# Four skipped fallback paths moved from blocks of their own into the next stage's programs

## The diff under test

The four general paths (`general` twice, and the ones of layers 1 and 2) lose their own block and their `retire`. Each is now a set of functions, one per engine, called in the programs of the next stage's block: at the head, except where the text of the diff shows another place. Everything in them, the reset steps too, stands under `If(R > 1)`, with a last `If` in which the engines wait for the path's end. The tiles of the paths now live beside those of the next stage; two scratch tiles of layer 2 take the place of a gather tile. The first six loads of layer 0's ring are issued in that stage's own block. The edge stage of layer 2 no longer waits for its last stores of `dense_w3`; the SyncE program of the node stage does.

```diff
         def general(name, dense, decayed, degrees, load_first=None, sp_loaded=None):
-            with stage():
...
-                with nc.Block() as block:
-                    @block.gpsimd
-                    def _(pool):
-                        R = reg_general(pool)
...
-                    @block.sync
-                    def _(sp):
-                        if load_first:
-                            load_first(sp)
-                        R = reg_general(sp)
-                        with sp.If(R > 1):
...
-                    @block.vector
-                    def _(dve):
-                        ahead(dve, g_free, f_add, f_dev)
-                        R = reg_general(dve)
-                        round_reset(dve, reset)
-                        with dve.If(R > 1):
...
-                retire()
+            over = sem(f"{name}_over")
...
+            def dve_part(dve):
+                R = reg_general(dve)
+                with dve.If(R > 1):
+                    ahead(dve, g_free, f_add, f_dev)
+                    round_reset(dve, reset)
+                    dve.wait_ge(g_exp, 1)
...
+                with dve.If(R > 1), dve.Fori(0, R - 1) as r:
...
+                with dve.If(R > 1):
...
+                    dve.wait_ge(over, 1)
...
+            def pe_part(pe):
+                R = reg_general(pe)
+                with pe.If(R > 1), pe.Fori(0, R - 1) as r:
...
+                with pe.If(R > 1):
...
+                    pe.wait_ge(over, 1)
+
+            return pool_part, sp_part, act_part, dve_part, pe_part
...
-            general("gen_w", A_w, False, True, load_first, first_loaded)
+            g_pool, g_sp, g_act, g_dve, g_pe = general("gen_w", A_w, False, True, load_first, first_loaded)
...
             with nc.Block() as block:
+                @block.gpsimd
+                def _(pool):
+                    g_pool(pool)
+
                 @block.sync
                 def _(sp):
+                    load_first(sp)
+                    g_sp(sp)
                     for u in range(RING, 3 * len(parts)):
...
+                    g_pe(pe)
                     u = 0
                     for l in range(3):
...
+                    g_act(act)
                     for c, (c0, w) in enumerate(CHUNKS):
                         act.wait_ge(sp_pe, c + 1)
...
                 def _(dve):
+                    g_dve(dve)
                     dve.wait_ge(sp_act, NCH)
...
-                with nc.Block() as block:
...
-                        round_reset(dve, l1_reset)
-                        ahead(dve, *s_gp, *s_s, *s_add, *s_m)
-                        R = reg_general(dve)
...
-                retire()
...
             l1_n, l1_tr, l1_add = sem("l1_normed"), sem("l1_transposed"), sem("l1_residual")
             with nc.Block() as block:
...
                 @block.vector
                 def _(dve):
+                    s_dve(dve)
                     den = OACC[:, :, D:D + 1]
...
+                    s_pe(pe)
                     pe.wait_ge(l1_n, 3)
...
-                        sp.wait_ge(b_st[0], 16 * 13)
-                        sp.wait_ge(b_st[1], 16 * 12)
...
-                        V.tensor_copy(relc[:], rel[:]).then_inc(reset2, 1)
-                        V.tensor_copy(basef[:], base0[:]).then_inc(reset2, 1)
-                        dve.wait_ge(reset2, 2)
-                        V.memset(QW[:], 0.0).then_inc(q_clr, 1)
...
-                retire()
...
-            TMP, JUNK = sb("l2_tmpT", [P, NP]), sb("l2_spare", [P, NP])
+            TMP, JUNK = (G1KV.rearrange("p k t d -> p (k t d)")[:, i * NP:(i + 1) * NP] for i in range(2))
...
+                @block.sync
+                def _(sp):
+                    w_sp(sp)
+
+                    sp.wait_ge(b_st[0], 16 * 13)
+                    sp.wait_ge(b_st[1], 16 * 12)
+
                 @block.tensor
                 def _(pe):
+                    w_pe(pe)
...
-        general("gen_w3", A_w3, True, False)
-
...
+            g_pool, g_sp, g_act, g_dve, g_pe = general("gen_w3", A_w3, True, False)
...
+                    g_pe(pe)
                     c_pe(pe)
```

More of the change, by code:

```diff
@@ new lines, in general @@
+            ST = sb(f"{name}_window", [P, NB, W])
+            g_clr, g_wld, g_set, g_exp = (sem(f"{name}_{s}") for s in ("cleared", "weights_in", "weights_ready", "decay"))
+            reset, upd, opened = (sem(f"{name}_{s}") for s in ("reset", "windows", "round"))
+            g_free, g_ld, g_st, g_go = (sem(f"{name}_{s}") for s in ("window_free", "window_in", "window_out", "window_go"))
+            f_oh, f_dmm, f_dev, f_m8, f_hh, f_mm, f_add, f_eq = (
+                sem(f"{name}_{s}") for s in ("onehots", "degrees", "degrees_added", "is_hi", "onehot_hi", "multiplied", "added", "equal"))
@@ new lines, in pool_part, with sp_part @@
+            def pool_part(pool):
+                R = reg_general(pool)
+                with pool.If(R > 1):
+                    nc.gpsimd.memset(GW[:], 0.0).then_inc(g_clr, 1)
+                    nc.gpsimd.memset(GN[:], 0.0).then_inc(g_clr, 1)
+            def sp_part(sp):
+                R = reg_general(sp)
+                with sp.If(R > 1):
+                    if degrees:
+                        sp_loaded(sp)
+                    sp.wait_ge(g_clr, 2)
+                    with nc.allow_non_contiguous_dma(reason="the general path"):
+                        for a, row in ((edge_weight, GW), (edge_weight_n2, GN)):
+                            for o, i in edge_tiles(a, row):
+                                sp.dma_start(o, i).then_inc(g_wld, 16)
+                with sp.If(R > 1), sp.Fori(0, R - 1) as r:
+                    with sp.Fori(0, NG) as g:
+                        n = r * NG + g
+                        sp.wait_ge(opened, r + 1)
+                        sp.sem_inc(g_go, 1)
+                        b = sp.value_load(basei[0:1, bass.ds(g, 1)], min_val=0, max_val=LAST)
+                        sp.wait_ge(g_free, n + 1)
+                        sp.sem_inc(g_go, 1)
+                        sp.dma_start(ST[:, :, :], dense[:, :, bass.ds(b, W)]).then_inc(g_ld, 16)
+                        sp.wait_ge(f_add, n * NB + NB + 1)
+                        sp.sem_inc(g_go, 1)
+                        sp.dma_start(dense[:, :, bass.ds(b, W)], ST[:, :, :]).then_inc(g_st, 16)
+                        sp.wait_ge(g_st, n * 16 + 16)
+                        sp.sem_inc(g_free, 1)
+                with sp.If(R > 1):
+                    if degrees:
+                        load_first(sp, g_loaded)
+                    sp.sem_inc(over, 1)
@@ new lines, in pe_part @@
+            def pe_part(pe):
+                R = reg_general(pe)
+                with pe.If(R > 1), pe.Fori(0, R - 1) as r:
+                    with pe.Fori(0, NG) as g:
+                        n = r * NG + g
+                        pe.wait_ge(f_oh, n * 2 + 2)
+                        if degrees:
+                            pe.wait_ge(f_dev, n + 1)
+                            for t in range(TILES):
+                                last = nc.tensor.matmul(ps[0][:, 0:W], ones[:], OHW[:, t, :], start=(t == 0), stop=(t == TILES - 1))
+                            last.then_inc(f_dmm, 1)
+                        for h in range(NB):
+                            pe.wait_ge(f_hh, n * NB + h + 1)
+                            pe.wait_ge(f_add, n * NB + max(h - 1, 0) + 1)
+                            if degrees and h == NB - 1:
+                                pe.wait_ge(f_dev, n + 2)
+                            for t in range(TILES):
+                                last = nc.tensor.matmul(ps[1 + h % 2][:, 0:W], LOH[:, t, :], OHH[:, h % 2, t, :],
+                                                        start=(t == 0), stop=(t == TILES - 1))
+                            last.then_inc(f_mm, 1)
+                with pe.If(R > 1):
+                    if degrees:
+                        pe.wait_ge(g_again, 1)
+                        fr_turn(pe)
+                        fr_rows(pe)
+                    pe.wait_ge(over, 1)
@@ new lines, in gnn, with pair_dst_onehot @@
+            C_PS = [big_ps[:, 2 * q:2 * q + 2, :] for q in range(2)]
+            O_PS = [big_ps[:, 4 + 2 * q:6 + 2 * q, :] for q in range(2)]
+            l1_reset, l1_made = sem("l1_reset"), sem("l1_general_made")
+            def pair_dst_onehot(s, done):
+                for h in range(2):
+                    V.tensor_tensor(OHD[:, s, h * TILES:(h + 1) * TILES, h * W:(h + 1) * W],
+                                    iota64[:, None, :].to_broadcast([P, TILES, W]),
+                                    st_rel[:, s, h * TILES:(h + 1) * TILES, None].to_broadcast([P, TILES, W]),
+                                    ALU.is_equal).then_inc(done, 1)
@@ new lines, in gnn @@
+            G_PAIRS = NG // 4
+            USES = NSC
+            s_st, s_win, s_ohd, s_gp = (pair(f"l1_{s}") for s in ("staged", "window", "dst_onehot", "pair_done"))
+            s_osd, s_c, s_e, s_m, s_s, s_o, s_add = (
```

(242 more changed lines are left out.)

661 lines of the change are left out of this document (187 added, 474 removed).

## What the kernel has to compute

```python
edge_index = stack([src, dst])
h = maximum(_layernorm(x), 0); x = x + L0(h)   # 3 x GCN:   out[dst] += norm * (h @ W)[src], with self loops
h = maximum(_layernorm(x), 0); x = x + L1(h)   # attention: scores = exp(clip(leaky_relu([h_i, h_j] @ a), -2, 2)), normalised per target
h = maximum(_layernorm(x), 0); x = x + L2(h)   # edge attention of 8 heads, Wo, batch norm, MLP, batch norm
h = maximum(_layernorm(x), 0); x = x + L3(h)   # out[dst] += norm * exp(-lam * dt) * h[src]
return x
```

## The kernel as it stood

| | |
|---|---|
| median of 3 runs | 2542.61 us |
| the profiled execution | 2539.67 us |
| its span | 2537.9 us |
| TensorE busy | 2286.5 us (90%) |
| VectorE / ScalarE / GpSimd busy | 65% / 49% / 30% |
| mean granted TensorE clock | 0.945 |
| DMA, mean over the span | 161 GB/s |

### Its profile

The page is one execution under the profiler, slowest core; times in us unless marked ns, Lnnn a source line. Parts: engine busy times, 40 slices in busy tenths (PEclk is TensorE's granted clock), DMA queues, the critical chain, the costliest instruction groups (busy, mean ns, idle before and its releaser), DMA issues. The chain is left out here.

```text
span 2537.9 us, 39348 instructions
## 1 busy us (share of the span) xinstructions
PE 2286.5 (90%) x13976; PEld 1857.7 (73%) x13976; DVE 1656.1 (65%) x3523; ACT 1247.9 (49%) x3186; POOL 762.7 (30%) x846
## 2 busy tenths in 40 slices
PE   4899999979999999888679889989999989985799
PEld 3799999955454545788568888889898889873444
DVE  4899999930000001799579989989999989983200
ACT  2799999930000000788235555555555555552400
POOL 2000000000000000000057777777777777750000
PEclk8899999979999999999889999998989999997799
DMA  4145434577788693755045455554545555440485
GB/s 100 40 130 156 142 111 138 154 232 268 235 314 285 239 315 115 130 106 115 19 145 165 138 165 145 158 164 138 164 138 165 144 158 165 139 132 27 169 305 184
DMA packets 449917, 409.34 MB, mean 161 GB/s; under 512 B 195434, under 2 KB 346964, under 8 KB 449706
## 3 DMA queue, kind: packets, MB, share of 16 engines
q1 hardware_dynamic: 406116, 299.56, 38.8%
q0 software_dynamic: 38432, 105.45, 14.1%
q10 hardware_dynamic: 5158, 1.61, 0.3%
HBM read 275.48 MB, written 110.58 MB: 152 GB/s over the span
## 5 line engine op out<-in xcount | busy, mean ns | idle before, releaser
L1588 POOL DMA_INDIRECT l_kv_rows<-rows_kv,src_i x784 | 741.9, 946 | 1014.7 <-POOLq L93 775.2
L1047 PE MATMUL psum<-l_dense_in,l_h_rows 128*128 128x512 f32 (+1 forms) x1050 | 419.5, 549 | 19.0 <-PEq L93 19.0
L1750 PE MATMUL psum<-w_onehot,w_lo_weighted 128*128 128x200 f32 (+5 forms) x1960 | 397.1, 351 | 9.5 <-DVE w_onehot L1660 9.5
L1750 PEld LDWEIGHTS psum<-w_onehot,w_lo_weighted 128*128 128x128 f32 x1960 | 353.1, 200 | 44.1 <-DVE w_onehot L1660 12.6
L715 PE MATMUL psum<-w_onehot,w_lo_weighted 128*128 128x200 f32 (+5 forms) x1960 | 376.7, 338 | 3.8 <-ACT w_lo_weighted L734 3.8
L1660 DVE TENSOR_SCALAR w_onehot<-psum,blk_key 128x200 f32<-128x200 f32 (+5 forms) x980 | 364.1, 414 | 0.0
L715 PEld LDWEIGHTS psum<-w_onehot,w_lo_weighted 128*128 128x128 f32 x1960 | 338.1, 192 | 24.5 <-DVE w_onehot L687 3.9
L1047 PEld LDWEIGHTS psum<-l_dense_in,l_h_rows 128*128 128x128 f32 x1050 | 182.2, 191 | 193.8 <-issue 193.8
L734 ACT ACTIVATE w_lo_weighted<-w_lo,blk_w 128x128 f32<-128x128 bf16 x980 | 310.7, 407 | 10.4 <-DVE w_lo L684 10.1
L1614 ACT ACTIVATE w_lo_weighted<-w_lo,blk_w 128x128 f32<-128x128 bf16 x980 | 307.4, 392 | 0.3 <-DVE w_lo L1654 0.3
L1089 DVE TENSOR_TENSOR l_layer_out<-psum,dinv_bcast 128x512 f32<-128x512 f32 (+1 forms) x21 | 13.1, 624 | 427.3 <-PE psum L1047 412.2
(11 more groups left out here) (275 smaller groups left out, 2671.7 us busy)
## 6 DMA issues: line engine op xcount, KB each, us to landing
l_dense_in<-dense_w SPq DMA_DIRECT2D x120, 1280.0 KB, 5.7
dense_w<-w_columns SPq DMA_DIRECT2D x26, 1600.0 KB
dense_w<-w_columns SPq DMA_DIRECT2D x12, 3200.0 KB
counts<-w_count_columns SPq DMA_DIRECT2D x25, 800.0 KB, 5.2
l_kv_rows<-rows_kv,src_i POOLq DMA_INDIRECT x784
l_q_window<-rows_q SPq DMA_DIRECT2D x196, 32.0 KB
rows_kv<-l_qkv_rows SPq DMA_DIRECT2D x5, 640.0 KB
l_dense_in<-dense_w SPq DMA_DIRECT2D x20, 132.5 KB
```

Source lines behind the costliest of these rows:

```text
L1047: last = nc.tensor.matmul(ps[i % 4][:, 0:w], HR[:, l % 2, h, :], RG[:, u % RING, h % HS, 0:w], start=(h == 0), stop=(h == NB - 1 and not o ...
L1588: pool.indirect_dma_start(out=KV[:, k, t, :], out_offset=None, in_=t_kv, in_offset=bass.IndirectOffsetOnAxis(ap=srcI[:, g, t:t + 1], axis= ...
L1750: last = nc.tensor.matmul(B_PS[j % 2][:, a:a + n], BLW[:, j % SL, t, :], BOH[:, j % SL, o:o + n], start=(t == 0), stop=(t == TB - 1), skip ...
```

## Expected

The prediction took TensorE's idle time between stages as what the change touches: 9 + 10 + 3 = 22 us off 2542.6, so 2520.5 us, range 2508 to 2531.

## On the chip

About level: a run takes 0.26% less time than it did.

The changed kernel takes 2538.43 us (median of 20 runs, 2532.82 to 2542.92), the kernel before 2544.76 us in 20 runs beside it (2538.5 to 2548.26): ratio 0.9974, 95% interval 0.9967 to 0.9981. That is 6.3 us or 0.26% faster, where 22 us were forecast.

A forecast was written before the change was run, and what follows sets the result against it.

The forecast's parts named there:

- the largest terms of the sum: Layer 0's head, -9 us, and the end of layer 2's edge stage, -10, of 22 us in all.
- Layer 0's head, forecast -9: Start of layer 0: TensorE waits only for the first loaded part, not the old block's end; 9 us saved.
- Layer 2's seam, forecast -10: End of layer 2's edge stage: waiting later for the last store starts TensorE near 2289.5, not 2299.47; -10 us.
- The other two seams, forecast -1.5 each: Remaining two seams: value load and branches stay, a 0.7 us reset and a barrier go; -1.5 us each.
- The granted clock stays at 0.50: After layer 2's edge stage: clock assumed still 0.50 after the shorter gap, as after the old one.
- The slower end: Layer 0 runs out of parts, losing the 9 us; loads and branches cost more at four heads: 2555 us; slower 0.04.
- Its other half: Slower end's second part: loads and branches in each engine's program cost 3 us more at each of four heads.

## Review

### Why the prediction was right in direction and wrong in size

Main cause of the outcome: the change took away block ends, reset steps and a wait, but kept on every engine the skip over the general path's long body, and that skip is most of what TensorE idles for at the four places where a general path stands (the seams). TensorE's long branches over these bodies took 23.9 us in the kernel before and 26.2 us in the changed one. With the four paths left out the kernel took 2514.5 us, 29.0 us less than the kernel before in the same runs; with the count's load and the branches kept but the bodies cut to one instruction 2516.5 us, 23.5 us less; the changed kernel, with full bodies, 2538.4 us, 6.3 us less. The 17 us between the last two gains (20.0 us of TensorE's idle time in the traces, 61.5 against 41.5) are the price of skipping long bodies, and the change did not touch it. (The idle time is less than the 26.2 us of branches, as at layer 0's head TensorE has to wait for its first data in any case.) The 6.3 us that it did bring are the shorter idle times at the seams: 8.2 us less in the traces, 5.0 of it in layer 2. So the direction was not luck, but the largest terms of the sum were wrong.

- Layer 0's head, forecast -9, came to -0.9, less than the same code varied between traces. The prediction took the block's end, behind SyncE's six load issues, for what held TensorE, and then reckoned "Now TensorE waits for the first part alone". That step failed: TensorE's own skip was put at nothing. TensorE spent 12.4 us there in two branches in both kernels. Before the change they ended at 561.0 us; SyncE, with its six issues (12.6 us, 10.9 by the forecast) and its own skip, was at the block's end at 560.8, so taking its issues out of TensorE's way left a wait just as long. With the paths left out TensorE does wait for the first part: its first matmul comes 6.7 us after the first issue (5.7 by the forecast), and the wait is named a DMA wait. In the changed kernel it comes after 14.25 us, and with the loads held back until TensorE was past its branches it still idled 18.6 us against 18.1. The changed kernel's TensorE was waiting for its own program. The instruction queue's packets, one of them between 556 and 558 us, came in the midst of loads that kept the DMA engines at 100%; without loads ahead of them the two branches took 6.6 us instead of 12.4.
- Layer 2's seam, forecast -10, came to -5.0. The barrier, the count's load and the branch were priced at some 4 us after the store's issue, and 9.4 passed, 6.2 of them in one branch of TensorE (3.8 before, when the store had ended): the instruction packets came only at 2292 us, where the store's data ended. With the store issued behind the branch the idle time was 8.4 us instead of 12.0; with the wait put back, 15.1. So the later wait was worth 3.1 us, as the store that is no longer waited for still delays the fetch.
- The other two seams, forecast -1.5 each, came to -2.0 in layer 1 and -0.3 at layer 3's head. That they would keep the load and the branches was right; most of it is the skipped length, as the run with bodies of one instruction shows: VectorE idles 2.2 us there in layer 1 instead of 4.9.
- The granted clock stays at 0.50 behind layer 2's seam: right. The 50 matmuls there took 10.84 us, 10.81 before, and 10.30 even behind an idle time of only 3.8 us.
- The slower end, that layer 0 runs out of parts when it begins with few, did not come: no matmul of it waited for a load later on, in the changed kernel or without the paths, where it began 7.6 us earlier relative to the loads. Its other half, loads and branches that cost 3 us more at each head than the old blocks, did not come either: TensorE's long branches took the same within 0.2 us, but for the one in layer 2, which took 2.4 us more, and no seam grew. What was missed is that they had cost this much in the old blocks already.

The Trainium skill says of this, on the page "Runtime: NRT & Kernel Launch", section "Instruction fetch mechanics", that a taken branch to a target outside the loaded window "forces a DMA fetch of the target page before execution can continue". The traces agree: TensorE's branches over long bodies took 3.2 to 7.9 us each, those over one instruction at most 0.36 us, and the skip costs 20 us of idle time more over four seams when the bodies are long.

### What to carry to other kernels

A fallback that is skipped is not free: count what TensorE idles between the last instruction ahead of the skip and the first behind it, and compare it with a run that has the body cut to one instruction before pricing a change there. Where an engine idles and the profile names only "issue" or a block end, look at the durations of its branches and into the DMA queue list for instruction packets. A transfer issued just ahead of a skip delays it. To issue it after the skip paid where the next stage does not need its data (3.6 us of idle time for the store in layer 2), and not where it does (18.6 us against 18.1 with layer 0's loads held back).

### What the runs showed of the hardware

Fetching program text shares the DMA engines with data. In layer 2 no instruction packet moved from 2286 to 2291 us while a store of 1.6 MB filled the engines, and four came within the next 2.5 us; with that store held back TensorE's long branch took 3.9 us instead of 6.2, and its idle time fell by 3.6 us. Behind queued loads the fetch does not wait for all of them: at layer 0's head the two packets of the queue q8, which by their place carry TensorE's text, began 4.1 and 3.3 us after their branches while the loads went on, and 1.0 and 0.6 us after them with the loads held back. The skip is not cheap on free engines either: these 3.9 us in layer 2 were taken with no data moving. The load of the count depends on the traffic too: 0.3 us on TensorE in layer 1, 0.9 beside the store in layer 2, 1.2 at layer 0's head. Where a skip is short (one instruction behind each branch), loading the count and branching cost 4.7 us over the four seams, and none of it at layer 0's head, where TensorE waits for data longer.
